# Upper parts first in every product of tokens and weights, with the wait for the lower parts in the middle of the product

## The diff under test

`exact_product` now gets each term as weights first and tokens second, whichever is stationary, and a flag `tokens_stay` says which is which. It issues the six matmuls with the tokens' upper part first (for each chunk: upper weights, lower weights) and then the three with their lower part. A function `tokens_lo_made`, if given, is called ahead of the seventh matmul and puts the wait there. The callers wait for the upper part ahead of the first matmul and for the lower part in the middle of their first product: `ml`, `mr`, `q`, `out`, `w0`, `w1`. `lin`, `k`, `v` and `w2` get the new order but no middle wait. In `q` and `out` the single wait for the later of two VectorE events becomes two. ACT signals each half of `swap` by itself.

```diff
-def exact_product(nc, out, terms):
-    for k, (lhs_hi, lhs_lo, rhs_hi, rhs_lo) in enumerate(terms):
-        nc.tensor.matmul(out, lhs_hi, rhs_hi, start=(k == 0), stop=False)
-        nc.tensor.matmul(out, lhs_hi, rhs_lo, start=False, stop=False)
-        last = nc.tensor.matmul(out, lhs_lo, rhs_hi, start=False, stop=(k == len(terms) - 1))
+def exact_product(nc, out, terms, tokens_stay=False, tokens_lo_made=None):
+    pairs = [(w, t_hi) for w_hi, w_lo, t_hi, _ in terms for w in (w_hi, w_lo)]
+    pairs += [(w_hi, t_lo) for w_hi, _, _, t_lo in terms]
+    for k, (w, t) in enumerate(pairs):
+        if k == 2 * len(terms) and tokens_lo_made is not None:
+            tokens_lo_made()
+        last = nc.tensor.matmul(out, t if tokens_stay else w, w if tokens_stay else t,
+                                start=(k == 0), stop=(k == len(pairs) - 1))
     return last
...
             def ml(s, i):
                 weights_made(pe, g, phase, 3 * l + LEFT, i)
-                pe.wait_ge(dve_done[s], DV[s](f"t_lo_{l}", i))
-                project_T(bufs[s], bufs[s].rows[l], LEFT).then_inc(pe_done[s], 1)
+                pe.wait_ge(dve_done[s], DV[s](f"t_hi_{l}", i))
+                project_T(s, i, bufs[s].rows[l], LEFT).then_inc(pe_done[s], 1)
...
         def q(s, i):
-            pe.wait_ge(dve_done[s], DV[s].all(i, ("t_lo", 0), ("o_lo", 1)))
+            pe.wait_ge(act_done[s], AC[s]("t_hi", i))
+            if later(i):
+                pe.wait_ge(dve_done[s], DV[s]("o_lo", i - 1))
...
+            def tokens_lo_made():
+                pe.wait_ge(dve_done[s], DV[s]("t_lo", i))
+            project_T(bufs[s], bufs[s].ps_row, WQ, tokens_lo_made).then_inc(pe_done[s], 1)
...
             more = not isinstance(i, int) or i + 1 < ITER
-            pe.wait_ge(dve_done[s], DV[s].all(i, ("o_lo", 0), *([("t_lo", -1)] if more else [])))
+            pe.wait_ge(act_done[s], AC[s]("o_hi", i))
+            if more:
+                pe.wait_ge(dve_done[s], DV[s]("t_lo", i + 1))
...
+            def tokens_lo_made():
+                pe.wait_ge(dve_done[s], DV[s]("o_lo", i))
...
             def w1(s, i):
                 weights_made(pe, g, phase, 3 * l + ON, i)
-                pe.wait_ge(act_done[s], AC[s](f"swap_{l}", i))
-                project(bufs[s], 0, 1, ON)
+                pe.wait_ge(act_done[s], AC[s](f"swap_hi_{l}", i))
+
+                def tokens_lo_made():
+                    pe.wait_ge(act_done[s], AC[s](f"swap_lo_{l}", i))
+                project(bufs[s], 0, 1, ON, tokens_lo_made)
```

More of the change, by code:

```diff
@@ L690, in hT, with project_T @@
                 mm.then_inc(pe_done[s], 1)
-            def project_T(b, out, m):
+            def project_T(s, i, out, m):
+                b = bufs[s]
+                def tokens_lo_made():
+                    pe.wait_ge(dve_done[s], DV[s](f"t_lo_{l}", i))
                 for o in range(C):
@@ L695, in project_T @@
                         (g.w_hi[:, SLOTS[phase][3 * l + m], c, o * P:(o + 1) * P], g.w_lo[:, SLOTS[phase][3 * l + m], c, o * P:(o + 1) * P],
-                         b.t_hi[:, c], b.t_lo[:, c]) for c in range(C)])
+                         b.t_hi[:, c], b.t_lo[:, c]) for c in range(C)],
+                        tokens_lo_made=tokens_lo_made if o == 0 else None)
                 return mm
@@ L717, in lin @@
                     mm = exact_product(nc, b.ps[:, 2 * l + t, 0:FEAT], [
-                        (b.t_hi[:, c, at], b.t_lo[:, c, at], g.w_hi[:, SLOTS[phase][3 * l + LIN], c], g.w_lo[:, SLOTS[phase][3 * l + LIN], c])
-                        for c in range(C)])
+                        (g.w_hi[:, SLOTS[phase][3 * l + LIN], c], g.w_lo[:, SLOTS[phase][3 * l + LIN], c], b.t_hi[:, c, at], b.t_lo[:, c, at])
+                        for c in range(C)], tokens_stay=True)
                 mm.then_inc(pe_done[s], 1)
@@ L1015, in hT, with project_T @@
             mm.then_inc(pe_done[s], 1)
-        def project_T(b, out, m):
+        def project_T(b, out, m, tokens_lo_made=None):
             for o in range(C):
@@ L1044, in v @@
                 mm = exact_product(nc, b.ps[:, t, 0:FEAT], [
-                    (b.t_hi[:, c, at], b.t_lo[:, c, at], g.w_hi[:, SLOTS[phase][WV], c], g.w_lo[:, SLOTS[phase][WV], c])
-                    for c in range(C)])
+                    (g.w_hi[:, SLOTS[phase][WV], c], g.w_lo[:, SLOTS[phase][WV], c], b.t_hi[:, c, at], b.t_lo[:, c, at])
+                    for c in range(C)], tokens_stay=True)
             mm.then_inc(pe_done[s], 1)
@@ L1101, in out @@
             hi, lo = (o[:].rearrange("p (c t) g k -> p c t (g k)", c=C) for o in (b.o_hi, b.o_lo))
+            def tokens_lo_made():
+                pe.wait_ge(dve_done[s], DV[s]("o_lo", i))
             for t in range(T):
                 mm = exact_product(nc, b.ps[:, 2 + t, 0:FEAT], [
-                    (hi[:, c, t], lo[:, c, t], g.w_hi[:, SLOTS[phase][WO], c], g.w_lo[:, SLOTS[phase][WO], c]) for c in range(C)])
+                    (g.w_hi[:, SLOTS[phase][WO], c], g.w_lo[:, SLOTS[phase][WO], c], hi[:, c, t], lo[:, c, t]) for c in range(C)],
+                    tokens_stay=True, tokens_lo_made=tokens_lo_made if t == 0 else None)
             mm.then_inc(pe_done[s], 1)
@@ L1480, in hT, with project @@
                 mm.then_inc(pe_done[s], 1)
[L1482 removed]
+            def project(b, t, bank, m, tokens_lo_made=None):
                 if m == ON:
```

27 lines of the change are left out of this document (15 added, 12 removed).

## The computation

```
h = relu(layernorm(x)); x = x + L0(h, adj)   # graph layer, twice inside: W_left, W_right, W_lin
h = relu(layernorm(x)); x = x + L1(h, adj)   # attention, 12 heads of 32: Wq, Wk, Wv, Wo
h = relu(layernorm(x)); x = x + L2(h, adj)   # attention, 12 heads of 32: Wq, Wk, Wv, Wo
h = relu(layernorm(x)); x = x + L3(h, adj)   # graph layer, twice inside: Wl, Ws, Wr

L0, per inner layer:  u = h (h W_left^T)^T on and above the diagonal, h (h W_right^T)^T below
                      att = exp(u / sqrt(384)) * adj, divided by its row sum
                      h = relu(layernorm(att (h W_lin^T + b)))
L1, L2:               q, k, v = h Wq^T, h Wk^T, h Wv^T + bv
                      out = softmax(q k^T / sqrt(384) + bias from adj) v Wo^T + bo
L3, per inner layer:  att = softmax(h h^T / sqrt(384)) * adj, divided by its row sum
                      h = relu(layernorm(att_above (h Wl^T) + att_diag (h Ws^T) + att_below (h Wr^T)))
```

## Baseline

| | |
|---|---|
| median of three runs | 2964.77 us |
| the profiled execution | 2966.38 us |
| its span, first to last instruction | 2964.6 us |
| mean granted TensorE clock | 0.993 of full |
| PE busy (matmuls) | 2769.1 us, 93% |
| PE weight loads busy | 2538.4 us, 86% |
| DVE busy | 2043.2 us, 69% |
| POOL busy | 1320.3 us, 45% |
| ACT busy | 1210.9 us, 41% |

### One profiled run, no edit

How to read it: one execution, slowest core, us unless ns; L and a number is a source line. 1 busy time by engine, 2 the same in 40 slices (tenths; PEclk the granted TensorE clock), 3 DMA queues, 4 the chain that set the end, 5 groups by cost and what they waited for, 6 DMA issues and landing times.

```text
span 2964.6 us, 85207 instructions
## 1 busy us (share of the span) xinstructions
PE 2769.1 (93%) x34304; PEld 2538.4 (86%) x34304; DVE 2043.2 (69%) x3932; ACT 1210.9 (41%) x1941; POOL 1320.3 (45%) x2315
## 2 busy tenths in 40 slices
PE   6999999999998999999999999999899999999997
PEld 6888888888888888888888888888888888888886
DVE  4666666666677777777777777777667777777776
ACT  3333333333344333333333333343454544545453
POOL 1212122122224333333333333333388878888887
PEclk9999999999999999999999999999999999999999
DMA  4111111211112111111131111111111112111120
GB/s 147 41 59 58 58 58 39 66 51 58 58 51 76 44 46 46 46 43 44 47 95 47 44 43 46 46 44 58 49 44 53 53 35 71 35 53 53 37 69 32
DMA packets 116485, 158.86 MB, mean 54 GB/s; under 512 B 8000, under 2 KB 112320, under 8 KB 116416
## 3 DMA queue, kind: packets, MB, share of 16 engines
q1 hardware_dynamic: 116416, 157.88, 16.4%
HBM read 107.52 MB, written 50.33 MB: 53 GB/s over the span
## 4 chain that ended last, share of the span: by engine, by line
issue 42%; PE 31%; POOL 14%; DVE 8%; ACT 3%; DMA 1%; POOLq 0%; SPq 0%; ACTq 0%; DVEq 0%
PE ps L218 8%; PE ps L220 8%; PE ps L219 8%; POOL wide L860 4%; POOL wide L868 3%; PE ps L1541 3%; POOL x_rstd L835 1%; PE ps L1478 1%; DVE wide L1385 1%; POOL rstd L482 1%; PE ps L1519 1%; POOL small L473 1%; POOL bias L848 1%; ACT wide L549 1%; POOL x_rstd L458 1%
## 5 line engine op out<-in xcount | busy, mean ns | idle before, releaser
L218 PE MATMUL ps<-w_hi,split 128*128 128x384 f32 x2304 | 795.9, 345 | 5.8 <-DVE split L989 4.6
L220 PE MATMUL ps<-w_hi,split 128*128 128x384 f32 x2304 | 776.1, 337 | 0.0
L219 PE MATMUL ps<-w_lo,split 128*128 128x384 f32 x2304 | 775.8, 337 | 0.0
L218 PE MATMUL ps<-split,w_hi 128*128 128x256 f32 x2304 | 660.2, 287 | 46.3 <-DVE split L946 43.5
L220 PE MATMUL ps<-split,w_lo 128*128 128x256 f32 x2304 | 645.2, 280 | 0.0
L219 PE MATMUL ps<-split,w_hi 128*128 128x256 f32 x2304 | 645.1, 280 | 0.0
L218 PEld LDWEIGHTS ps<-split,w_hi 128*128 128x128 f32 x2304 | 434.9, 189 | 77.3 <-DVE split L946 52.6
L218 PEld LDWEIGHTS ps<-w_hi,split 128*128 128x128 f32 x2304 | 435.7, 189 | 33.0 <-issue 10.2
L220 PEld LDWEIGHTS ps<-split,w_lo 128*128 128x128 f32 x2304 | 437.3, 190 | 0.0
L219 PEld LDWEIGHTS ps<-split,w_hi 128*128 128x128 f32 x2304 | 435.4, 189 | 0.0
L219 PEld LDWEIGHTS ps<-w_lo,split 128*128 128x128 f32 x2304 | 434.1, 188 | 0.0
(11 more groups left out here) (131 smaller groups left out, 5002.3 us busy)
## 6 DMA issues: line engine op xcount, KB each, us to landing
x_after<-wide SPq DMA_DIRECT2D x96, 384.0 KB, 2.5
xin<-x_after SPq DMA_DIRECT2D x96, 384.0 KB, 3.3
xin<-in_x SPq DMA_DIRECT2D x32, 384.0 KB, 4.1
wide<-in_x SPq DMA_DIRECT2D x32, 384.0 KB, 3.6
wide<-x_after SPq DMA_DIRECT2D x32, 384.0 KB, 3.5
out<-wide SPq DMA_DIRECT2D x32, 384.0 KB, 2.7
w_raw<-in_w SPq DMA_DIRECT2D x4, 2304.0 KB, 12.3
adjin<-in_adj SPq DMA_DIRECT2D x32, 256.0 KB, 3.6
```

Source lines behind the costliest of these rows:

```text
L218: nc.tensor.matmul(out, lhs_hi, rhs_hi, start=(k == 0), stop=False)
L219: nc.tensor.matmul(out, lhs_hi, rhs_lo, start=False, stop=False)
L220: last = nc.tensor.matmul(out, lhs_lo, rhs_hi, start=False, stop=(k == len(terms) - 1))
```

## Expected

PE is busiest, but attention rounds hang on POOL's products behind VectorE's softmax chain. Query 6.8 + output 1.5 + start 0 - added waits 0 = 8.3 us, taking the median from 2964.77 to 2956.5; range 2946 to 2968.

## On the chip

The kernel needs nearly the same time, 0.32% less.

The changed kernel takes 2955.28 us (median of 8 runs, 2953.16 to 2958.97), the kernel before 2964.41 us in the same series (8 runs, 2963.22 to 2968.01). The ratio is 0.9968, with a 95% interval of 0.9957 to 0.9979: about 9 us less, 6 to 13. The profiled execution has a span of 2953.8 us, 10.8 less than before.

What follows compares the result with a forecast made beforehand.

Steps and rivals of the forecast that it cites:

- The query wait: Attention rounds: query product starts after t_hi, not t_lo; 0.24 us less a round, 6.8 us in all, bounds 0 and 12.0.
- The chain: Second half of an attention round: earlier query product moves the key copy, ScalarE's three copies, then the normalisation 0.24 us earlier.
- Rounds of 37.9 us: Sign in the attention phases: a round takes 37.9 us instead of 38.12.
- The wait for POOL: Sign in attention: PE's transposes of the probabilities wait for POOL's multiplication some 45 to 55 us, up from 17.
- The first rival: Whole kernel: PE alone sets the time and all gaps come back, 45 us, 2919.8 us; chance 0.08.
- the transposes on POOL's heels in both halves: Attention round: transposes at 1415.31 and 1433.15 start as POOL's products are ready; evidence against PE alone setting the time.
- The output wait: Change from attention to last graph phase: six output matmuls run ahead of o_lo; 1.5 us gained, bounds 0 and 3.4.
- The start: Very start: first product about 1 us earlier, but second stream's transposes wait for their normalisation; gain 0, at most 1.0.
- The order and the added waits: All products' matmul order, and 256 satisfied middle waits in the graph phases: cost 0.
- The third rival: Graph phases: middle wait breaks the run-ahead of weight loads, 0.12 us a wait, 31 us; 2987 us in all; chance 0.10.

Runs made afterwards that it cites:

- e2: Kernel before with the new order of the nine matmuls and the middle wait in the query product alone: 2956.61 us, ratio 0.9972.
- e6: Changed kernel with POOL's multiplication on 8 of the 64 keys only (softmax division left out for the others): 2908.57 us, ratio 0.9812.
- e1: Kernel before with the new order of the nine matmuls, every wait still ahead of the first matmul: 2963.86 us, ratio 0.9997.
- e4: Kernel before with the new order and middle waits in the two graph phases alone: 2960.05 us, ratio 0.9986.
- e7: Changed kernel with a middle wait in every product of the graph phases, 640 more, all already satisfied: 2953.53 us, ratio 0.9965.
- e3: Kernel before with the new order and the middle wait in the output product alone: 2957.95 us, ratio 0.9979.
- e5: Kernel before with POOL's multiplication on 8 of the 64 keys only (softmax division left out for the others): 2950.98 us, ratio 0.9953.
- e12: Kernel before with 24 instructions that do nothing ahead of PE's program: 2964.81 us, ratio 0.9999.
- e13: Kernel before with 64 instructions that do nothing ahead of PE's program: 2965.06 us, ratio 1.0000.
- e9: Changed kernel with stream 1's statistics and normalisation put behind its factors, products and transposes, as in stream 0: 2943.01 us, ratio 0.9929.
- e11: Changed kernel with stream 1's statistics and normalisation later, stream 0's transposes reordered, and first right products waiting at their heads again: 2942.09 us, ratio 0.9925.
- e10: Changed kernel with stream 0's transposes in the order first, second, third: 2951.24 us, ratio 0.9949.

## Looking back

### Why the prediction was right, and where it was not

The time came out where it was forecast, 2955.3 against 2956.5, but one of its steps missed, and 4 us of the trace's gain belong to no step.

- **The query wait** was taken at 0.24 us a round and 6.8 us; 0.21 and 6.0 were measured, and e2 shows that it is this wait alone. The chain was as told: query product, key copy (0.70 us earlier against POOL, forecast 0.85), copies (0.21), normalisation (0.18, forecast 0.24). Rounds of 37.9 us were named as the sign; they take 37.93. The wait for POOL was to rise to 45 to 55 us and rose to 43.6, a little short.
- **The first rival** (PE alone, 45 us) fell here, and e6 shows what it needed: with POOL out of the way the change gives 42.4 us. The Trainium skill ("Perfetto Trace Analysis", "Optimization Strategy") says to find the gaps on the most-contended engine and make what they wait for come sooner; the rival read it so that the whole gap comes back, which fits e6 and not the changed kernel, though the gap to be had was 43.7 us in the one and 43.5 in the other. The row that decided it beforehand was the transposes on POOL's heels in both halves.
- **The output wait** was taken at 1.5 us; 1.3 to 1.8 were measured against e1, e2 and e4, which lack it. In the seven traces with this middle wait the step is 1.6 to 2.2 us, in the six without it -0.2 to 0.9. On the way there one number was off. The transposes came 9.4 us earlier than in the earlier trace rows while `o_lo` came 6.6 earlier: 2.8 us, where the working had 1.6. It assumed the low clock for all 18 matmuls; the six in advance ran at it, but by 2097.61 the full clock was back, and the twelve behind took 2.90 us, not 4.1. The step kept that case as its upper bound. 0.6 of the 2.8 was gone again at the last phase's first `t_lo`.
- **The start** is the step that failed: "Gain 0, at most 1.0." The gain was 0; what was left out is that the same idle time moves from ahead of the product to ahead of the transposes, and that a clock can fall behind it. The bounds had no end on the side of a loss, and 1.5 us were lost.
- **The order and the added waits** were taken at 0: e1 (0.9997) and e7 (0.9965 with 640 waits more) say so. The third rival's restart of the stream isn't there. The Trainium skill ("TensorE: Matmul & The Clock Gate", "Step-by-step: what each phase is for") has PE pulling weight loads ahead of products in flight; e7 shows that a satisfied wait in between does not make that dearer by any measurable time.
- **Not in the sum at all**: the pause in the scores (2.1 us) and the last phase (1.9 us). The kernel before has seven pauses of the "issue" kind over 0.3 us, all near a phase change, and the prediction took them as fixed. e3 and e4 had 4.7 to 4.9 us from the last phase without an edit that explains it. They are of the size of the term that was being predicted. The pauses in the scores go with code that lands late; what makes it late, and what sets the last phase's rounds, stays open. e5, e12 and e13 take away that it lies in the place or the form of PE's code.

That the time came out within 1.3 us of the forecast is thus partly luck: the terms that the sum did not have (1.3 lost, 2.1 and 1.9 gained) leave 2.7 of the trace's 10.7 us, and the rounds gave 0.8 less than was summed.

### What to carry to other kernels

A gap on the busiest engine is worth only what the second-longest loop leaves: look, some steps behind the gap, for a place where another engine's product arrives just when this engine asks for it, and price the change there by what moves in that other engine's queue. An upper bound by removal (e6) says what the gap could be worth, and two edits of the loop's order lists (e9, e11) were worth more than the wait. Before claiming a few microseconds for an edit, run the kernel with something that does nothing: traces of the same order stray by up to 2.3 us here, and some stretches move by 2 to 5 us with edits elsewhere.

### What the runs showed of the hardware

- A satisfied semaphore wait ahead of the seventh of nine matmuls costs nothing that shows: 640 of them, 0.9965 against 0.9968.
- With the first product early, the granted clock behind 1.2 to 2.3 us of idle time fell in two kernels (1.95 us idle, then 0.57 over three microseconds; 1.35, then 0.78) and stayed at 1.00 in four, among them that with the longest idle time (2.26 us, e10).
- PE pauses of 0.3 to 1.9 us that no engine released come and go near the phase changes, with PE's instructions unchanged too (e5). Those in the scores, 57 over 0.3 us in fourteen traces, all end 1.2 to 1.6 us after a 16 KB packet of instructions has landed.
